# Splitting x and the up weights into pairs of fp16 instead of fp32r, with power-of-two scales found on the chip

## What was changed

The split parts are fp16 in place of fp32r. x is multiplied by 64 ahead of its split. Each block of the weights is divided by a power of two near the root mean square of its weights and multiplied by 64. Where a product is read, the scale is taken back: for Q and K in the rotation and mask tables, elsewhere as a scale for each partition in the SiLU or GELU. The GELU of two blocks becomes two instructions. The weights of FF to MOE are squared on ScalarE, summed and scaled on VectorE before the loop, and their low parts move from GpSimd to VectorE. The first batch's reading of x (x_high, x_channels, keep_x and x_low) is moved ahead of the loop, in among this preparation.

```diff
-        w_hi = sb("w_hi", [P, N_UP * P], F32R)
-        w_lo = sb("w_lo", [P, N_UP * P], F32R)
+        w_hi, w_lo = (sb(n, [P, N_UP * P], F16) for n in ("w_hi", "w_lo"))
...
-        x_hi, x_lo = (sb(n, [P, X_SPLIT * T], F32R) for n in ("x_hi", "x_lo"))
+        x_hi, x_lo = (sb(n, [P, X_SPLIT * T], F16) for n in ("x_hi", "x_lo"))
...
 # TensorE, ahead of the loop
-                pe.wait_ge(s_ones, 2)
-                pe.wait_ge(s_amax, 1)
-                nc.tensor.matmul(banks[:, A, 0:CHUNK], ones[:, :], square_sums[:, :], start=True, stop=True).then_inc(s_all, 1)
+                pe.wait_ge(s_ones, 3)
+                for i in range(2):
+                    pe.wait_ge(s_amax, i + 1)
+                    nc.tensor.matmul(banks[:, A + i, 0:CHUNK], ones[:, :], square_sums[i][:, :], start=True, stop=True).then_inc(s_all, 1)
...
 # ScalarE
-                    nc.scalar.copy(split_of(x_hi, s), banks[:, R, :]).then_inc(s_xhi, 1)
+                    nc.scalar.activation(split_of(x_hi, s), banks[:, R, :], ACT.Copy, scale=ROW_UNIT).then_inc(s_xhi, 1)
...
-                    nc.scalar.activation(gated, banks[:, R + 1, :], ACT.Silu, bias=vec[:, 3:4]).then_inc(s_gs, 1)
+                    nc.scalar.activation(gated, banks[:, R + 1, :], ACT.Silu, bias=vec[:, 3:4],
+                                         scale=unit[:, GATED:GATED + 1]).then_inc(s_gs, 1)
...
-                    nc.scalar.activation(ff[:, :], ff[:, :], ACT.Gelu).then_inc(s_gelu, 1)
+                    for k in range(2):
+                        last = nc.scalar.activation(ff[:, k * T:(k + 1) * T], ff[:, k * T:(k + 1) * T], ACT.Gelu,
+                                                    scale=unit[:, FF + k:FF + k + 1])
+                    last.then_inc(s_gelu, 1)
...
+                    back = unit[:, SHARED + k:SHARED + k + 1]
...
-                        nc.scalar.activation(bank, bank, ACT.Silu).then_inc(s_sil, 1)
+                        nc.scalar.activation(bank, bank, ACT.Silu, scale=back).then_inc(s_sil, 1)
...
                 act.wait_ge(s_wff, 16)
                 fold_rms(FF, GATED)
+                act.wait_ge(s_wscaled, 1)
+                high_weights(Q, V)
                 act.wait_ge(s_rms, 2)
-                high_weights(FF, SHARED)
                 act.wait_ge(s_wlate, 16)
-                high_weights(SHARED, N_UP)
+                nc.scalar.activation(probs[:, FF * P:N_UP * P], w_raw[:, FF * P:N_UP * P], ACT.Square).then_inc(s_square, 1)
+                x_high(0)
+                x_channels(0)
+                keep_x(0)
+                act.wait_ge(s_wscaled, 2)
+                high_weights(FF, N_UP)
...
 # VectorE
-                    nc.vector.tensor_tensor(split_of(x_lo, s), banks[:, R, :], split_of(x_hi, s).bitcast(F32),
-                                            ALU.subtract).then_inc(s_xlo, 1)
+                    nc.vector.scalar_tensor_tensor(split_of(x_lo, s), banks[:, R, :], ROW_UNIT, split_of(x_hi, s),
+                                                   ALU.mult, ALU.subtract).then_inc(s_xlo, 1)
...
+                def powers(group, first, last):
+                    blocks = slice(first, last)
+                    dve.wait_ge(s_all, group + 1)
...
+                    w = w_raw[:, first * P:last * P].rearrange("p (a c) -> p a c", c=P)
+                    nc.vector.tensor_tensor(w, w, inverse_w[:, blocks].unsqueeze(2).broadcast_to([P, last - first, P]),
+                                            ALU.mult).then_inc(s_wscaled, 1)
+
+                def sum_squares(group, first, last):
+                    nc.vector.tensor_reduce(square_sums[group][:, 0:last - first],
+                                            probs[:, first * P:last * P].rearrange("p (a c) -> p a c", c=P),
+                                            AX, ALU.add).then_inc(s_amax, 1)
...
+                dve.wait_ge(s_whi, 1)
+                low_weights(Q, V)
+                dve.wait_ge(s_square, 1)
+                sum_squares(1, FF, N_UP)
+                powers(1, FF, N_UP)
+                x_low(0)
+                dve.wait_ge(s_whi, 2)
+                low_weights(FF, N_UP)
...
 # GpSimd
-                for i in range(-6, 0):
-                    body(i)
-                pool.wait_ge(s_whi, 2)
-                low_weights(FF, SHARED)
-                pool.wait_ge(s_whi, 3)
-                low_weights(SHARED, N_UP)
-                for i in range(0, NB + 3):
+                for i in range(-6, NB + 3):
                     body(i)
```

More of the change, by code:

```diff
@@ L12 @@
 F32 = mybir.dt.float32
-F32R = mybir.dt.float32r
 F16 = mybir.dt.float16
@@ L48 @@
 X_SPLIT = 4
+ROW_UNIT = 64.0
 N_HIDDEN = 5
@@ L145, in build @@
         k_heads = sb("k_heads", [P, 2, 4 * T], F16)
-        w_squares, ones = sb("w_squares", [P, 2 * P]), sb("ones", [P, P])
-        square_sums = sb("square_sums", [P, CHUNK])
-        power, inverse_w = sb("power", [P, 2]), sb("inverse_w", [P, 2])
+        ones = sb("ones", [P, P])
+        square_sums = [sb(f"square_sums{i}", [P, CHUNK]) for i in range(2)]
+        power, inverse_w, unit = (sb(n, [P, N_UP]) for n in ("power", "inverse_w", "unit"))
         both = sb("both", [P, 1])
@@ L191, in build @@
         s_rms, s_centre, s_whi, s_wlo = sem("rms_folded"), sem("v_centre_step"), sem("weights_high"), sem("weights_low")
+        s_square, s_wscaled = sem("weights_squared"), sem("weights_scaled")
         s_ones = sem("ones_set")
@@ L339, in project_v_gate @@
                     if is_first(s):
-                        pe.wait_ge(s_centre, 3)
+                        pe.wait_ge(s_centre, 4)
                         pe.wait_ge(s_vgate, 16)
@@ L484, in block_up @@
                     if is_first(s):
-                        pe.wait_ge(s_wlo, 3)
+                        pe.wait_ge(s_wlo, 2)
                     if k == 0:
@@ L714, in block_silu @@
                     bank = banks[:, (R + 2, R + 1, R + 2, R, R + 1, R + 2, R + 2, R, R + 1, R + 2)[k], :]
+                    back = unit[:, SHARED + k:SHARED + k + 1]
                     if k < N_SH:
                         wait(act, s_dn, N_BLK * (s - 1) + N_BLK - N_HIDDEN + k + 1)
-                        nc.scalar.activation(hidden[k], bank, ACT.Silu).then_inc(s_sil, 1)
+                        nc.scalar.activation(hidden[k], bank, ACT.Silu, scale=back).then_inc(s_sil, 1)
                     else:
-                        nc.scalar.activation(bank, bank, ACT.Silu).then_inc(s_sil, 1)
+                        nc.scalar.activation(bank, bank, ACT.Silu, scale=back).then_inc(s_sil, 1)
                 def silu_of_sum(s):
@@ L749, in _ @@
                 fold_rms(Q, FF)
-                act.wait_ge(s_rms, 1)
-                high_weights(Q, V)
                 act.wait_ge(s_zero, 1)
                 def body(i):
-                    x_high(i)
-                    x_channels(i)
-                    keep_x(i)
+                    if i != 0:
+                        x_high(i)
+                    if i != 0:
+                        x_channels(i)
+                    if i != 0:
+                        keep_x(i)
                     y_channels(i - 2)
@@ L1019, in _ @@
                 nc.vector.memset(ones[:, :], 1.0).then_inc(s_ones, 1)
-                nc.vector.memset(square_sums[:, :], 0.0).then_inc(s_ones, 1)
+                nc.vector.memset(square_sums[0][:, :], 0.0).then_inc(s_ones, 1)
+                nc.vector.memset(square_sums[1][:, :], 0.0).then_inc(s_ones, 1)
                 nc.vector.memset(v_heads[:, :], 0.0).then_inc(s_zero, 1)
@@ L1025, in body @@
                 def body(i):
-                    x_low(i)
+                    if i != 0:
+                        x_low(i)
                     if i + 2 != 0:
@@ L1066, in _ @@
                 statistics(0)
-                dve.wait_ge(s_ones, 2)
-                dve.wait_ge(s_rms, 1)
[L1069 to L1073, removed]
@@ L1074, in _ @@
-                nc.vector.tensor_tensor(w_lo[:, Q * P:V * P], w_raw[:, Q * P:V * P], w_hi[:, Q * P:V * P].bitcast(F32),
-                                        ALU.subtract).then_inc(s_wlo, 1)
+                def powers(group, first, last):
+                    blocks = slice(first, last)
+                    dve.wait_ge(s_all, group + 1)
+                    nc.vector.tensor_scalar(power[:, blocks], banks[:, A + group, 0:last - first], 1.0 / (P * P), 2.0 ** -120,
+                                            ALU.mult, ALU.max).then_inc(s_power, 1)
+                    bits = power[:, blocks].bitcast(I32)
+                    dve.wait_ge(s_power, 6 * group + 1)
+                    nc.vector.tensor_scalar(bits, bits, 1, None, ALU.logical_shift_right).then_inc(s_power, 1)
+                    dve.wait_ge(s_power, 6 * group + 2)
+                    nc.vector.tensor_scalar(bits, bits, 127 << 22, None, ALU.add).then_inc(s_power, 1)
+                    dve.wait_ge(s_power, 6 * group + 3)
+                    nc.vector.tensor_scalar(bits, bits, 0x7F800000, None, ALU.bitwise_and).then_inc(s_power, 1)
```

(40 more changed lines are left out.)

## The computation

```python
xn = layernorm(x)
# s: retention, 16 heads of 8 channels, with a gate, and a GELU branch
q, k, v, ff = split((xn / rms(xn) * rms_w) @ w_qkvff.T)        # 128, 128, 128, 256 columns
q, k = xpos(q), xpos(k)
y = group_norm(((q @ k.T) * hd**-0.5 * decay_mask) @ v) * gn_w + gn_b
y = (silu(xn @ w_gated.T + b_gated) * y) @ w_proj.T + b_proj
s = xn + gelu(ff) @ w_ff.T + y
# g: 4 of 16 experts for each token, chosen by group, and a shared one
moe = sum_e(combine[:, e] * (silu(xn @ expert_up[e]) @ expert_down[e]))
g = silu(moe + silu(xn @ shared_up) @ shared_down)
return x + s * g
```

## The kernel as it stood

| what | value |
|---|---|
| time, 3 runs | median 572.49 us (569.94 to 573.11) |
| profiled execution | 569.89 us, span 568.1 us |
| TensorE (PE) busy | 521.2 us, 92% of the span |
| TensorE weight loads (PEld) busy | 355.4 us, 63% |
| VectorE (DVE) busy | 404.2 us, 71% |
| ScalarE (ACT) busy | 421.5 us, 74% |
| GpSimd (POOL) busy | 342.9 us, 60% |
| chain that ended last | TensorE 90%, of it line 317 (the split products) 33% and line 523 (weights down) 25% |
| 298 to 364 us, two batches | TensorE 65.88, ScalarE 54.13, VectorE 51.91, GpSimd 42.78 us busy of 66; granted clock 1.00 |
| first 35 us | TensorE 10.75, VectorE 22.82, ScalarE 12.97, GpSimd 27.43 us busy |

### One profiled run, no edit

The page is one execution under the profiler, slowest core; times in us unless marked ns, Lnnn a source line. Parts: engine busy times, 40 slices in busy tenths (PEclk is TensorE's granted clock), DMA queues, the critical chain, the costliest instruction groups (busy, mean ns, idle before and its releaser), DMA issues.

```text
span 568.1 us, 25892 instructions
## 1 busy us (share of the span) xinstructions
PE 521.2 (92%) x10674; PEld 355.4 (63%) x10674; DVE 404.2 (71%) x1238; ACT 421.5 (74%) x807; POOL 342.9 (60%) x508
## 2 busy tenths in 40 slices
PE   0468979989999999999999999999999999999993
PEld 0346656765766667676766666676767676676651
DVE  4793946848588796968697786868687786858441
ACT  3255757866788878878788888878787888788662
POOL 8782645654576686756675766856675766825221
PEclk9998988989999999999999999999999999999998
DMA  8406136051151816442341807242331707350320
GB/s 281 101 4 167 24 96 90 11 169 40 57 131 30 175 23 165 42 142 65 95 91 58 149 22 162 24 132 56 103 84 58 115 21 160 23 169 19 107 84 18
DMA packets 49940, 50.64 MB, mean 89 GB/s; under 512 B 13920, under 2 KB 30608, under 8 KB 49888
## 3 DMA queue, kind: packets, MB, share of 16 engines
q1 hardware_dynamic: 49072, 48.42, 37.0%
q10 hardware_dynamic: 576, 1.25, 0.7%
q0 software_dynamic: 240, 0.37, 0.2%
HBM read 45.27 MB, written 4.75 MB: 88 GB/s over the span
## 4 chain that ended last, share of the span: by engine, by line
PE 90%; issue 4%; DVE 3%; POOL 1%; DMA 1%; ACT 0%; POOLq 0%; ACTq 0%; DVEq 0%
PE banks L317 33%; PE banks L523 25%; PE banks L323 7%; PE banks L475 5%; PE banks L403 4%; PE banks L417 4%; PE banks L430 4%; PE banks L388 3%; PE banks L345 3%; PE banks L478 2%; DMA x_in<-x 1%; POOL xn L1151 1%; DVE pairs L937 0%; DVE k_heads L847 0%; ACTq L235 0%
## 5 line engine op out<-in xcount | busy, mean ns | idle before, releaser
L523 PE MATMUL banks<-hidden,w_dn 128*128 128x512 f32 x320 | 165.2, 599 | 0.2 <-issue 0.2
L317 PE MATMUL banks<-x_hi,w_hi 128*128 (+1 forms) x240 | 148.9, 620 | 3.4 <-DVE x_lo L811 2.6
L915 DVE TENSOR_TENSOR hidden<-banks,spread_w 128x512 f32<-128x512 f32 x128 | 86.9, 686 | 68.5 <-ACT banks L719 63.4
L719 ACT ACTIVATE banks<-banks 128x512 f32<-128x512 f32 x128 | 73.3, 581 | 44.5 <-PE banks L317 43.3
L317 PE MATMUL banks<-x_hi,w_lo 128*128 (+1 forms) x240 | 97.5, 406 | 0.8 <-issue 0.8
L317 PE MATMUL banks<-x_lo,w_hi 128*128 (+1 forms) x240 | 97.9, 408 | 0.0
L665 ACT COPY v_heads<-v_rows 32x128 f32<-32x128 f32 x256 | 75.6, 295 | 3.4
L317 PEld LDWEIGHTS banks<-x_hi,w_hi 128*128 128x128 f32 x240 | 47.1, 196 | 38.7 <-issue 29.5
L1223 POOL TENSOR_TENSOR y_gated<-gated,y_t 128x512 f32<-128x512 f32 x16 | 20.5, 1283 | 80.4 <-issue 72.8
L523 PEld LDWEIGHTS banks<-hidden,w_dn 128*128 128x128 f32 x320 | 57.6, 191 | 12.0 <-issue 1.2
L317 PEld LDWEIGHTS banks<-x_lo,w_hi 128*128 128x128 f32 x240 | 47.2, 197 | 27.7 <-issue 25.0
(11 more groups left out here) (142 smaller groups left out, 1073.5 us busy)
## 6 DMA issues: line engine op xcount, KB each, us to landing
spread_w<-comb_dram SPq DMA_DIRECT2D x256, 128.0 KB, 3.1
x_in<-x SPq DMA_DIRECT2D x16, 256.0 KB, 5.7
r_all<-r_dram SPq DMA_DIRECT2D x16, 256.0 KB
out<-result SPq DMA_DIRECT2D x16, 256.0 KB, 3.2
rope<-t_rope ACTq DMA_DIRECT2D x2, 512.0 KB, 9.9
w_dn<-w_down SPq DMA_DIRECT2D x1, 832.0 KB, 12.2
w_raw<-w_up SPq DMA_DIRECT2D x1, 640.0 KB, 9.1
comb_dram<-comb_t SPq DMA_DIRECT2D x16, 32.0 KB, 1.6
```

The costliest lines, as they stand in the source:

```text
L317: last = nc.tensor.matmul(banks[:, bank, :], w[a][:, block * P:(block + 1) * P], xs[c], start=i == 0, stop=i == 2)
L523: nc.tensor.matmul(banks[:, O, :], w_dn[:, at:at + P], hidden[k % N_HIDDEN], start=k == 0, stop=k == N_BLK - 1).then_inc(s_dn, 1)
L719: nc.scalar.activation(bank, bank, ACT.Silu).then_inc(s_sil, 1)
L915: nc.vector.tensor_tensor(hidden[k % N_HIDDEN], banks[:, (R + 2, R + 1, R + 2, R, R + 1, R + 2, R + 2, R, R + 1, R + 2)[k], :], spread_w[m ...
```

## Forecast, written ahead of the run

TensorE was taken to set the pace from batch 3 on. 572.5 us, less 12 for shorter products, plus 2 for new waits and 2 for the start, gave about 564 us, 8 in 10 between 557 and 574.

## Timing with the edit

Slower: a run takes 0.55% more time than it did.

The changed kernel takes 574.0 us (median of 20 runs, 568.55 to 579.08); the kernel before takes 571.21 us (20 runs, 566.74 to 575.86). The ratio is 1.0055, with a 95% interval from 1.0031 to 1.0078: slower by about 3 us, where 564 us was forecast. The profiled execution of the changed kernel took 576.61 us, 6.7 us more than the one before, so the pair of traces shows more of a difference than the medians do.

What follows compares the result with a forecast made beforehand.

Steps and rivals of the forecast that it cites:

- the start: Before the loop: VectorE's added preparation costs about 7 us, GpSimd drops 3.83 us of low weights; net 2 us more.
- The products: TensorE's 720 split products: 0.233 us each falls to 0.213 to 0.218 in fp16, about 17 ns less, 12 us in all.
- That nearly all of it lies on the path: TensorE sets the pace from batch 3 on, so nearly all the 12 us saved on products shortens the kernel.
- ScalarE's longer SiLU: ScalarE in each batch: SiLU 687 ns against 581, split GELU perhaps 0.3 us; stays under TensorE, 2 us allowed for waits.
- The strongest other side: Split products stay at 0.233 us, longer start and ScalarE's 1.5 us per batch remain: about 578 us; slower by over 0.5%: 0.15.

## Review

### Why the prediction was wrong

The forecast was 564 us and faster; the kernel became 0.55% slower, 574.0 against 571.2 us. The main cause is the start, forecast to cost 2 us: the first score products begin at 45.2 us and not at 36.4, 8.8 us later. The second cause, of about the same size, is that the shorter products gave back little in the middle: twelve steps became 2.6 us shorter, where the forecast's own numbers give 9.0. An estimate from the pair of traces, which lie 6.7 us apart: with a start only 2 us longer, 6.8 us less, the kernel would have been about as fast as before; the missing gain in the middle kept it from being faster.

Two runs bear on the start. With the start alone held up in the kernel before, so that its first scores came at 43.7 us, the time rose by 1.9% (1.2 to 2.6%), or 6.3 us by the medians of all executions. With one statement moved in the changed kernel, so that its first scores came at 38.7 us, the ratio to the kernel before was 1.0010 (0.9979 to 1.0041) on another chip, and not 1.0055. A third run fits less well: with the whole start of the kernel before put into the changed kernel, the first scores came at 37.2 us, and still four of five executions took 591.2 to 592.4 us, against 587.6 for the kernel before on that chip; the fifth took 582.3. An early start is thus not enough for the gain.

- **The products, forecast from 0.233 to about 0.215 us each, some 17 ns less: right.** They fell to 0.2167 us; 720 times 16.6 ns is 12.0 us of TensorE's own time. With fp32r put back and all else of the change kept, the kernel was 2.5% (2.0 to 3.0%) slower than before, on another chip; against 0.55% with fp16, the type returns most of what the rest costs. The forecast put the gain down to a shorter weight load, and the load did go from 190 to 98 ns; that the load is what sets the pace of the products was not tried alone. The Trainium skill, "TensorE: Matmul & The Clock Gate", section "Weight-path perf modes", ties a fast weight load to 128 weights of a type other than FP32; the trace is in line with it, with 98 ns in fp16 against 190 in fp32r, which the profile lists as f32. The Trainium skill, "TensorE: Matmul & The Clock Gate", section "Back-to-back issue gap", gives 518 cycles at 2.4 GHz as the isolated gap from product to product for 512 columns; the trace has 520 (0.2167 us at 2.4 GHz).
- **That nearly all of it lies on the path: the second step that failed.** Of 9.0 us that 45 products a step should give in twelve steps of the middle, 2.6 came in the first pair of traces. The state updates, 128 small products in one run, took 6.1 us beyond their smooth time in those steps against 1.3 before, with idle time on TensorE that the profile gives no releaser for; after the two longest such pauses, 1.5 and 1.6 us, the granted clock fell to 1.2 GHz, and these two steps took 34.0 us each. On two more chips the fp16 kernels lost 11 to 18.5 us there and those with fp32r 7.5 to 10. That faster products meet more of these pauses is seen in every comparison made, with one trace of each kernel; why is open.
- **ScalarE's longer SiLU, forecast at 687 ns and off the path: right as far as the runs show.** It took 665 ns. Without any scale operand the SiLU took 580 ns and the kernel still ran at 1.0085 (1.0048 to 1.0122) of the kernel before, on another chip.
- **The start, forecast at 2 us more net: the first step that failed.** The forecast counted some 7 us of VectorE's new work ahead of the first K (measured: 7.7, from 20.5 to 28.2 us; the squares it gave to VectorE ran on ScalarE) and set against it the 3.83 us of low weights that GpSimd no longer does. By these two alone the rotation of K would have begun when its input was there, at 28.9 us, 2.3 us later than before, as forecast. It left out what else stands in GpSimd's queue: the statistics of batch 1, 16 small instructions in 5.8 us, which stand ahead of the first rotation and wait for VectorE's row statistics. Those moved from 16.1 to 26.0 us, behind the whole preparation, so GpSimd waited 12.75 us, and the rotation began at 32.7 us: 3.8 us more. With the row statistics taken first, it began at 28.6 us. The last 2.7 us are pauses of TensorE in the state updates of batch 0, which took 6.12 us and not 1.55; the forecast had no term for them.
- **The clock and the end: not in the forecast.** From 35 to 70 us TensorE ran at a granted clock of 0.71, against 0.95 before. The late start does not explain that by itself: with the start held up in the kernel before it was 0.90. The end grew by 2.8 us in the first pair of traces, in part with pauses of 1.1 and 1.4 us without a releaser; it was not tried alone.
- **The strongest other side, that a product stays at 0.233 us in fp16 and the time is 578 us: wrong in its reason.** The products did get shorter; the loss came from the start and from the pauses.

What stays open is the cause of the pauses in the state updates. The Trainium skill, "Runtime: NRT & Kernel Launch", section "Instruction fetch mechanics", says that instructions come in blocks of 16 KiB, 256 at a time. The traces agree on the size of the transfers (0.34 MB in 21 packets on one instruction queue, 16,384 bytes each), and 128 loads with 128 products are 256 instructions. The times do not bear it out inside the loop: in the trace of the changed kernel no packet of that queue starts between 156 and 535 us, and none of the other instruction queue between 367 and 398 us or between 479 and 517 us, while the two longest pauses there lie at 394 and 490 us. For the pauses in batch 0, which come before the same two products, the 108th and the 120th, in all four traces with the whole longer start, no run shows a cause.

### What to carry to other kernels

When one engine's preparation grows, follow what its later instructions release: here a row statistic moved behind the preparation held another engine's queue, and the wait added 3.8 us to the 2.3 us that the longer work cost by itself. Work done once before a pipelined loop is for the most part paid in full when the loop has no idle time: a start held up by 7.3 us cost 6.3 us by the medians. Set it against what the loop really gives back, and not against the products' own saving alone: 12 us were forecast, and the twelve middle steps gave 2.6. Move what the next engine's queue begins with ahead of what only a later step needs.

### What the hardware showed that was not expected

A run of 128 products of 32 by 32 took 1.29 us in some steps and up to 4.8 us in others of the same kernel, with pauses of 0.2 to 2.1 us inside it and no releaser in the profile; in batch 0 it took up to 8.1 us, with pauses of up to 3.4 us. The kernel before took 571.2, 582.4 and 587.6 us on three chips, a spread of 2.9%, more than the change itself makes.
